# Six local-attention layers on one core: score in two parts, new engine orders, result stored in three groups

## The chip, the cores and the metric

The kernel runs on one core of a Trainium2 chip. The metric is the device time of one execution in microseconds (us), lower is better. A core has five engines with instruction streams of their own: TensorE (PE; its weight loads are listed apart as PEld), VectorE (DVE), ScalarE (ACT), GpSimd (POOL) and SyncE (SP, which here issues the DMAs). They meet only at semaphores.

## What is computed

Input is x, 4 x 512 rows of 128 numbers in float32. First come three blocks (cross attention, a quantised feed-forward, a second attention), which the change doesn't touch. Then come six local layers; each is, cut to what matters:

```
def attn_layer(x, Wqkv, qs, ksc, Wo):
    q, k, v = split(x @ Wqkv, 3)              # 16 heads of 64
    q = rotary(l2norm(q) * qs);  k = rotary(l2norm(k) * ksc)
    sim = q . k * 8, each window of 32 rows against itself and the window before, masked
    return (softmax(sim) @ v) @ Wo
def ffn_layer(x, g, bln, W1, b1, W2, b2):
    a, gate = split(layernorm(x) @ W1 + b1, 2)
    return a * gelu(gate) @ W2 + b2
for i in range(6):
    x = attn_layer(shift_tokens(x), ...) + x
    x = ffn_layer(shift_tokens(x), ...) + x
```

The output is x plus what the six layers make of it.

## The kernel before

`local_layers` cuts the work into halves: a half is 256 rows of one of the four batches in one of the six layers, 48 in all (`HALVES`), numbered h. A half goes through about 43 jobs on TensorE: 12 `project` (two tiles of 128 rows, t, by six column blocks of 512, j; blocks 0 to 3 are q and k, 4 and 5 are v), 8 `turn_qk` (transposes), 2 `score` (one for each group g2 of four head pairs), 4 `turn_p`, 4 `weigh` (probabilities by v), 4 `turn_o`, `project_out`, `turn_mid`, `turn_xn`, three jobs of the first feed-forward layer and `second_layer`. The other engines have theirs: DVE takes sums for the norms (`norms`, L1272), scales q and k (`scale`, L1301), subtracts the maximum (`shift`), divides (`take_o`), adds the residual (`add_attention`, L1348) and does the layer norm; ACT squares and copies projections out of PSUM (`square`, `take_raw`), takes exponentials (`exps`), copies the transposes out and does the gelu, for which it changes its function table twice in each half (`use_gelu` L1541, `use_exp` L1552); POOL does the rotary embedding (`rotate`, L1220 to L1228).

Five halves are in flight at a time. Every engine has a function `work(halves)` that lists its jobs of one step in an order written out by hand: `run(2, score, 0)` is `score` with g2 = 0 of the half that entered two steps before. `all_halves` unrolls eight steps (one layer), loops over the layers 1 to 5, and adds the steps that fill and drain. Each engine does its list in that order and waits where an operand isn't there.

PSUM has eight banks of 512 float32 columns: 0 and 1 hold scores (`PB_S`), 2 and 3 the weighed values (`PB_O`), 7 small sums, and 4 to 6 are a ring of three (`BANKS`) that all other products of TensorE take in turn, in the order of the table `RING`. `ring_free` makes a job wait until the product three places before it has been copied out.

A `score` begins with two matmuls that write the mask (L1642), and then has, for each of the four head pairs, 16 pieces of 32 rows (L1650). One piece is two loads of weights and two matmuls in the instruction stream: a score is 128 weight loads and 128 matmuls. A `weigh` (L1685) is 64 and 64.

At the end, after all halves, TensorE turns the 16 tiles of the result back (L1815, L1816), four ahead at most; DVE adds each to `x_sb` (L1450); and then, in a program block of its own, `store` writes all 1 MB with one DMA (L1824).

Of the kernel before, what the change touches and what calls it, by code (L numbers as in the profile page):

```python
# [948 lines left out]
def local_layers(nc, x_sb, ident, shared, a):  # L949
# [7 lines left out]
    with ExitStack() as ctx:  # L957
# [3 lines left out]
        def sem(name):  # L961
# [9 lines left out]
        RING = [("project", 0, 5), ("project", 1, 0), ("xn",), ("o", 0), ("qk", 0, 2), ("qk", 0, 3), ("gates_0_1",),  # L971
                ("qk", 1, 0), ("gate_2_value_0",), ("qk", 1, 1), ("values_1_2",), ("qk", 1, 2), ("project", 1, 1),
                ("qk", 1, 3), ("project", 1, 2), ("project", 1, 3), ("second_layer",), ("project", 1, 5), ("p", 3),
                ("o", 1), ("project", 0, 0), ("p", 0), ("qk", 0, 0), ("o", 2), ("project", 0, 1), ("p", 1), ("o", 3),
                ("project", 0, 2), ("project", 0, 3), ("project_out",), ("p", 2), ("qk", 0, 1), ("mid",),
                ("project", 0, 4), ("project", 1, 4)]
        BEHIND = [2, 1, 4, 3, 2, 2, 4, 2, 4, 2, 4, 2, 1, 2, 1, 1, 4, 2, 3, 3, 0, 2, 1, 3, 0, 2, 3, 0, 0, 3, 2, 1, 3,
                  1, 1]
# [67 lines left out]
        f_turned, f_done = sem("f_turned"), sem("f_done")  # L1046
# [6 lines left out]
        def half(l, b, u):  # L1053

            return 2 * (B * l + b) + u
# [72 lines left out]
        def _(sp):  # L1128
# [61 lines left out]
            next_layer(L - 1, None)  # L1190

# [53 lines left out]
        def _(dve):  # L1245
# [119 lines left out]

            def normalise(l, b, u):
# [14 lines left out]
                last.then_inc(xn_ready, 1)  # L1381

# [25 lines left out]
            def work(halves):  # L1408
                run = at_half(halves)
                run(1, norms_ready, 1)  # L1410
                run(2, shift, 1)
                run(1, inverse_norms, 1)
                run(3, take_o, 2)
                run(1, scale, 1, 0)
                run(0, norms, 0, 0)
                run(3, take_o, 3)
                run(2, shift, 2)
                run(1, scale, 1, 1)
                run(0, norms, 0, 1)
                run(0, norms, 0, 2)  # L1420
                run(0, norms, 0, 3)
                run(2, take_o, 0)
                run(3, add_attention)
                run(0, norms_ready, 0)
                run(3, statistics)
                run(1, take_v, 0, 4)
                run(0, inverse_norms, 0)
                run(3, normalise)
                run(1, take_v, 0, 5)
                run(0, scale, 0, 0)  # L1430
                run(2, take_o, 1)
                run(0, norms, 1, 0)
                run(0, scale, 0, 1)
                run(3, hidden, 0)
                run(3, hidden, 1)
                run(3, hidden, 2)
                run(2, shift, 3)
                run(0, norms, 1, 1)
                run(1, shift, 0)
                run(0, norms, 1, 2)  # L1440
                run(0, norms, 1, 3)
                run(3, add_ffn)

            all_halves(dve, 4, work)

            for n in range(TILES):
                dve.wait_ge(f_turned, n + 1)
                k = 2 * (n % 4)
                xt = x_sb[:, n, :].rearrange("p (w d) -> p w d", w=2)
                dve.tensor_tensor(xt, xt, ps[:, k:k + 2, 0:DH], ALU.add).then_inc(f_done, 1)  # L1450
            dve.wait_ge(f_done, TILES)

        @block.scalar
        def _(act):
# [99 lines left out]
            def work(halves):  # L1554
                run = at_half(halves)
                run(3, take_qk, 1, 2)
                run(3, take_qk, 1, 3)
                run(2, square, 1, 1)
                run(2, take_raw, 1, 1)
                run(2, square, 1, 2)  # L1560
                run(2, take_raw, 1, 2)
                run(2, square, 1, 3)
                run(4, exps, 3)
                run(2, take_raw, 1, 3)
                run(3, exps, 0)
                run(3, take_v, 1, 5)
                run(2, norm_roots, 1)
                run(4, take_oT, 1)
                run(4, take_p, 3)
                run(1, square, 0, 0)  # L1570
                run(1, take_raw, 0, 0)
                run(3, take_p, 0)
                run(2, take_qk, 0, 0)
                run(3, exps, 1)
                run(4, take_oT, 2)
                run(1, square, 0, 1)
                run(1, take_raw, 0, 1)
                run(3, take_p, 1)
                run(4, take_oT, 3)
                run(1, square, 0, 2)  # L1580
                run(3, exps, 2)
                run(1, square, 0, 3)
                run(1, take_raw, 0, 2)
                run(1, take_raw, 0, 3)
                run(3, take_p, 2)
                run(2, take_qk, 0, 1)
                run(1, norm_roots, 0)
                run(4, variance_root)
                run(2, take_v, 1, 4)
                run(0, use_gelu)  # L1590
                run(1, square, 1, 0)
                run(1, take_raw, 1, 0)
# [293 lines left out]
```

## Time and profile before

| | us |
|---|---|
| median of 3 runs | 2111.31 (2110.09 to 2112.6) |
| the profiled execution | 2111.59 |
| its span, first to last instruction | 2109.4 |
| mean granted TensorE clock, share of full speed | 0.962 |
| first L1619 (the local layers begin on TensorE) | 260.7 |
| `turn_mid` (L1719) of half 0, and of half 47 | 376.0, 2086.2 |

| engine | busy us | share of the span |
|---|---|---|
| PE | 1891.3 | 90% |
| PEld | 1281.3 | 61% |
| DVE | 1395.7 | 66% |
| ACT | 1472.5 | 70% |
| POOL | 1525.3 | 72% |

A matmul's record runs from its start to a modelled end, and records of one engine overlap. What a job costs TensorE is therefore read as the time from its first matmul's start to the next job's first start.

### The profile page before, as it was taken

The page shows a single profiled execution, that of the slowest core. Times are in us where ns is not written, and L with a number is a line of the kernel's source. Part 1 is how long each engine was busy: PE and PEld are TensorE (multiplying, and loading weights), DVE is VectorE, ACT ScalarE, POOL GpSimd, SP SyncE. Part 2 cuts the span into 40 slices and gives each one's busy share as a digit, 9 for nine tenths or more (in the row PEclk, how much of TensorE's full clock was granted, in tenths as well). Part 3 has the DMA queues.
Part 4 walks back from the last instruction along what each step waited for, and adds up shares of the span by engine and source line. Part 5 has one row for each costly group of instructions (what it writes and reads, how often), then busy time and mean ns, then how long its engine had stood idle before and what let it go on. Part 6 is the DMA issues. An engine that isn't in the chain of part 4 may idle for free. (4 is left out here: it accounts for less than half of the span.)

```text
span 2109.4 us, 81580 instructions
## 1 busy us (share of the span) xinstructions
PE 1891.3 (90%) x32022; PEld 1281.3 (61%) x32022; DVE 1395.7 (66%) x3031; ACT 1472.5 (70%) x2923; POOL 1525.3 (72%) x795
## 2 busy tenths in 40 slices
PE   7998547899999998999999999999999999999985
PEld 4666324566666665666666666666666656666663
DVE  3588535677767776766776677767677666677653
ACT  4567468777767776777777777767777767777742
POOL 1389658777877877877777778778777778777730
PEclk8899579999999999999999999999999999999997
DMA  3500001011112111021111121011211101111110
GB/s 93 163 1 1 4 27 30 20 33 31 33 28 83 31 33 29 23 73 38 33 31 34 28 82 31 22 32 31 68 43 33 31 21 33 50 33 28 33 31 21
DMA packets 50223, 80.36 MB, mean 38 GB/s; under 512 B 13179, under 2 KB 35501, under 8 KB 49069
## 3 DMA queue, kind: packets, MB, share of 16 engines
q1 hardware_dynamic: 49149, 73.94, 12.6%
q8 instruction: 269, 4.41, 0.9%
q10 hardware_dynamic: 528, 1.05, 0.2%
q14 instruction: 117, 0.96, 0.1%
q0 software_dynamic: 160, 0.00, 0.0%
HBM read 23.48 MB, written 3.57 MB: 13 GB/s over the span
## 5 line engine op out<-in xcount | busy, mean ns | idle before, releaser
L1220 POOL TENSOR_TENSOR rot<-raw,tab 128x1024 f32<-128x1024 f32 x192 | 452.9, 2359 | 373.2 <-DVE raw L1301 212.2
L1619 PE MATMUL ps_l<-wqkv,xT 128*128 (+1 forms) x1152 | 596.9, 622 | 47.3 <-ACT raw L1468 12.7
L1222 POOL TENSOR_TENSOR raw<-raw,tab 128x1024 f32<-128x1024 f32 x192 | 452.5, 2357 | 15.1
L1272 DVE TENSOR_REDUCE ps_l<-sq 128x8 f32<-128x512 f32 x384 | 260.2, 688 | 96.7 <-ACT sq L1462 96.7
L1462 ACT ACTIVATE sq<-ps_l 128x512 f32<-128x512 f32 x384 | 230.1, 599 | 130.5 <-PE ps_l L1619 128.9
L1619 PEld LDWEIGHTS ps_l<-wqkv,xT 128*128 128x128 f32 x1152 | 191.0, 192 | 186.9 <-issue 106.8
L1627 PE MATMUL ps_l<-ident,rot 128*128 128x128 f32 x1536 | 229.1, 277 | 19.0 <-POOL rot L1228 9.0
L1513 ACT ACTIVATE prT_l<-ps_l 128x512 f32<-128x512 f32 x192 | 114.8, 598 | 181.1 <-PE ps_l L1663 181.1
L1301 DVE TENSOR_TENSOR raw<-raw,ps_l 128x1024 f32<-128x1024 f32 x192 | 232.3, 1210 | 0.3
L1227 POOL TENSOR_TENSOR rot<-rot,raw 128x1024 f32<-128x1024 f32 x96 | 226.0, 2354 | 7.5
L1468 ACT ACTIVATE raw<-ps_l 128x512 f32<-128x512 f32 x384 | 225.9, 603 | 7.7 <-POOL rot L1228 7.7
L1627 PEld LDWEIGHTS ps_l<-ident,rot 128*128 128x128 f32 x1536 | 178.3, 143 | 79.4 <-issue 44.3
L1228 POOL TENSOR_TENSOR rot<-rot,raw 128x1024 f32<-128x1024 f32 x96 | 226.0, 2354 | 0.0
L1685 PE MATMUL ps_l<-v_l,prT_l 64*32 64x65 f32 x6144 | 173.6, 226 | 13.5 <-issue 11.3
L1685 PE MATMUL ps_l<-vs,prT_l 64*32 64x65 f32 x6144 | 168.7, 226 | 12.8 <-issue 12.8
L1710 PE MATMUL ps_l<-oT,lwo 128*128 128x256 f32 x768 | 175.5, 382 | 2.3 <-ACT oT L1520 2.3
L1710 PEld LDWEIGHTS ps_l<-oT,lwo 128*128 128x128 f32 x768 | 146.8, 191 | 42.4 <-issue 21.5
L1318 DVE TENSOR_REDUCE mx_l<-ps_l 128x8 f32<-128x512 f32 x192 | 131.0, 682 | 62.6 <-PE ps_l L1650 62.5
L1685 PEld LDWEIGHTS ps_l<-v_l,prT_l 64*32 64x32 f32 x6144 | 136.3, 106 | 51.3 <-issue 50.6
L1650 PEld LDWEIGHTS ps_l<-kT_l,qT 64*32 64x32 f32 x12288 | 128.2, 105 | 60.6 <-issue 60.2
L1520 ACT ACTIVATE oT<-ps_l 128x512 f32<-128x512 f32 x192 | 114.6, 597 | 71.4 <-PE ps_l L1701 68.1
L1332 DVE TENSOR_TENSOR o_l<-ps_l,den_l 128x512 f32<-128x512 f32 x192 | 132.8, 691 | 45.0 <-PE ps_l L1701 41.3
(227 smaller groups left out, 3525.1 us busy)
## 6 DMA issues: line engine op xcount, KB each, us to landing
vs<-v_l SPq DMA_DIRECT2D x48, 390.0 KB, 3.8
vs<-v_l SPq DMA_DIRECT2D x120, 130.0 KB, 3.4
vs<-v_l SPq DMA_DIRECT2D x48, 260.0 KB, 3.2
wqkv<-in_wqkv SPq DMA_DIRECT2D x6, 1536.0 KB, 8.3
lwo<-in_lwo SPq DMA_DIRECT2D x48, 64.0 KB
vw_flat<-vw_rows SPq DMA_DIRECT2D x4, 616.0 KB
vw<-vw_flat SPq DMA_DIRECT2D x4, 576.0 KB, 4.2
lw<-in_w SPq DMA_DIRECT2D x6, 341.0 KB
```

Of the source, the lines that this page charges most:

```text
L1220: pool.tensor_tensor(w, r, tab[:, u, 2 * k, t:t + 1, :].broadcast_to([P, HEADS, DH]), ALU.mult).then_inc(rot_step, 1)
L1222: pool.tensor_tensor(r, r, tab[:, u, 2 * k + 1, t:t + 1, :].broadcast_to([P, HEADS, DH]), ALU.mult).then_inc(rot_step, 1)
L1227: pool.tensor_tensor(w[:, :, 0, :], w[:, :, 0, :], r[:, :, 1, :], ALU.add)
L1228: pool.tensor_tensor(w[:, :, 1, :], w[:, :, 1, :], r[:, :, 0, :], ALU.add).then_inc(rotated, 1)
L1272: dve.tensor_reduce(n2[:, t, 8 * j:8 * j + 8], sq[:, i % NSQ, :].rearrange("p (h d) -> p h d", d=DH), X_AXIS, ALU.add).then_inc(n2_done, 1)
L1301: dve.tensor_tensor(r, r, inverse, ALU.mult).then_inc(scaled, 1)
L1462: act.activation(sq[:, i % NSQ, :], ring("project", t, j), ACT.Square).then_inc(sq_ready, 1)
L1468: act.activation(raw[:, t, j * BANK:(j + 1) * BANK], ring("project", t, j), ACT.Copy).then_inc(raw_out, 1)
L1619: pe.matmul(ring("project", t, j), xT[:, b, c0:c0 + P], w, start=True, stop=True).then_inc(proj_made if j < 4 else values_projected[t], 1)
L1627: last = pe.transpose(ring("qk", t, g)[:, c * P:(c + 1) * P], rot[:, t, (4 * g + c) * P:(4 * g + c + 1) * P], ident[:, :])
L1685: last = pe.matmul(ps[WIN * g:WIN * g + WIN, PB_O + xy, j * DV:(j + 1) * DV], prT[rows, s % 2, j, WIN * g:WIN * g + WIN], places[xy][g][ro ...
L1710: last = pe.matmul(ring("project_out")[:, 0:HALF], wo[:, c, :], oT[:, c, :], start=(c == 0), stop=(c == PAIRS - 1))
```

## The change

`score` takes an argument `part`: part 0 has the waits, the mask and head pairs 0 and 1; part 1 has head pairs 2 and 3 and tells that the score is done. The lists of DVE, ACT and PE, and with them `RING` and `BEHIND`, are replaced by others of the same jobs (apart from the split); POOL's and SP's lists of the layers stay. The final transposes become `turn_result(g)` and the final additions `add_layers(g)`, for three groups of 8, 6 and 2 tiles, in PSUM banks 0 and 1, 2 and 3, and 0 and 1 again. The first two groups are turned just ahead of the last half's `turn_xn` and added just behind its `normalise`. SP stores each group when it has been added, in the block of the layers; `store` with its block is gone.

```diff
-def local_layers(nc, x_sb, ident, shared, a):
+def local_layers(nc, x_sb, ident, shared, a, out):
...
-        RING = [("project", 0, 5), ("project", 1, 0), ("xn",), ("o", 0), ("qk", 0, 2), ("qk", 0, 3), ("gates_0_1",),
...
+        RING = [("project", 0, 4), ("xn",), ("project", 1, 5), ("p", 3), ("gates_0_1",), ("gate_2_value_0",),
...
+        OUT = ((0, 8, 0), (8, 6, 2), (14, 2, 0))
...
+            for g, (n0, k, _) in enumerate(OUT):
+                sp.wait_ge(f_done, g + 1)
+                sp.dma_start(out.rearrange("b (i p) d -> p (b i) d", p=P)[:, n0:n0 + k, :], x_sb[:, n0:n0 + k, :]).then_inc(stored, 16)
+            sp.wait_ge(stored, 16 * len(OUT))
...
+            def add_layers(g):
+
+                n0, k, bank = OUT[g]
+                dve.wait_ge(f_turned, g + 1)
+                x = x_sb[:, n0:n0 + k, :].rearrange("p n (w d) -> p n w d", w=2)
+                y = ps[:, bank:bank + 2, 0:k * DH].rearrange("p w (n d) -> p n w d", n=k)
+                dve.tensor_tensor(x, x, y, ALU.add).then_inc(f_done, 1)
+
             def normalise(l, b, u):
...
                 last.then_inc(xn_ready, 1)
+                if isinstance(h, int) and h == HALVES - 1:
+                    add_layers(0)
+                    add_layers(1)
...
-            def score(l, b, u, g2):
+            def score(l, b, u, g2, part):
...
-                for j in range(QUAD):
+                for j in range(2 * part, 2 * part + 2):
...
-                last.then_inc(scores, 2)
+                if part == 1:
+                    last.then_inc(scores, 2)
...
+            def turn_result(g):
+
+                n0, k, bank = OUT[g]
+                pe.wait_ge(x_new, 4 * B + 2 * (HALVES - 2 * B) + n0 + k)
+                if g == 0:
+                    pe.wait_ge(shifted, STEPS * HALVES)
+                elif g == 1:
+                    pe.wait_ge(o_out, STEPS * HALVES)
+                else:
+                    pe.wait_ge(f_done, 1)
+                for i in range(k):
+                    b, t = divmod(n0 + i, NT)
+                    pe.transpose(ps[:, bank, i * DH:(i + 1) * DH], xT[0:DH, b, t * P:(t + 1) * P], ident[0:DH, 0:DH])
+                    last = pe.transpose(ps[:, bank + 1, i * DH:(i + 1) * DH], xT[DH:P, b, t * P + 1:(t + 1) * P + 1], ident[DH:P, DH:P])
+                last.then_inc(f_turned, 1)
...
-            pe.wait_ge(x_new, 4 * B + 2 * HALVES)
...
+            turn_result(2)
```

**First place: TensorE, the second score of a half and what follows.** Before, in the loop's body: one projection, the mask, the whole score, and behind it a `turn_p` (L1663) and a `turn_qk` (L1627); a `weigh` stands next.

```order
L1619 MATMUL ps_l<-wqkv,xT 128x512
L31 REGISTER_ALU
L1642 MATMUL ps_l<-wmask,ident_bf_l 128x512 x2
L1650 MATMUL ps_l<-kT_l,qT 32x64 x64
L1659 REGISTER_ALU
L1073 REGISTER_ALU
L1663 MATMUL ps_l<-ident,pr_l 128x128 x4
L1624 REGISTER_ALU
L1627 MATMUL ps_l<-ident,rot 128x128 x4
```

Now, from the mask on (L1655 is the mask, L1663 the score, L1677 `turn_p`, L1639 `turn_qk`, L1714 and L1715 `turn_o`; the score's other 32 pieces follow one more `turn_qk`, and behind them stand a `turn_p` and two projections ahead of the next `weigh`):

```order
L1655 MATMUL ps_l<-wmask,ident_bf_l 128x512 x2
L1663 MATMUL ps_l<-kT_l,qT 32x64 x32
L1673 REGISTER_ALU
L1072 REGISTER_ALU
L1677 MATMUL ps_l<-ident,pr_l 128x128 x4
L1091 REGISTER_ALU
L1639 MATMUL ps_l<-ident,rot 128x128 x4
L1072 REGISTER_ALU
L1714 MATMUL ps_l<-ident,o_l 128x2x64
L1715 MATMUL ps_l<-ident,o_l 128x2x2x32
```

The 64 pieces that stood in one row are now two rows of 32, with four short jobs between them; the first score's two rows have two projections between them.

**Second place: TensorE, from `project_out` to `turn_mid`.** Before (L1710 is `project_out`, L1663 `turn_p`, L1627 `turn_qk`, L1719 `turn_mid`):

```order
L1710 MATMUL ps_l<-oT,lwo 128x256 x8
L1659 REGISTER_ALU
L1069 ISA
L1663 MATMUL ps_l<-ident,pr_l 128x128 x4
L1069 REGISTER_ALU
L1627 MATMUL ps_l<-ident,rot 128x128 x4
L1719 MATMUL ps_l<-ident,xmid 128x128 x2
L1619 MATMUL ps_l<-wqkv,xT 128x512 x3
```

Now (L1724 is `project_out`, L1639 `turn_qk`, L1631 `project`, L1714 and L1715 `turn_o`):

```order
L1724 MATMUL ps_l<-oT,lwo 128x256 x8
L1070 REGISTER_ALU
L1639 MATMUL ps_l<-ident,rot 128x128 x4
L1072 REGISTER_ALU
L1631 MATMUL ps_l<-wqkv,xT 128x512
L1639 MATMUL ps_l<-ident,rot 128x128 x4
L1714 MATMUL ps_l<-ident,o_l 128x2x64
L1715 MATMUL ps_l<-ident,o_l 128x2x2x32
```

A `weigh`, a `turn_qk` and a projection follow before `turn_mid`: seven jobs stand between the two where two stood. Behind `turn_mid` now stand a `turn_p`, the mask and half of the first score, two projections and the other half, and then `turn_xn`; before there were four projections.

**Third place: DVE, the end of the program.** Before:

```order
L1372 TENSOR_TENSOR ps_l<-ps_l,ln_z 128x2
L1374 SCALAR_TENSOR_TENSOR rs<-ps_l,ln_y 128x2
L1379 TENSOR_SCALAR xn_l<-ps_l,ln_mv,rs 128x128 x2
L1392 SCALAR_TENSOR_TENSOR hid<-ps_l,lb,gate 128x256 x2
L1392 SCALAR_TENSOR_TENSOR hid<-ps_l,lb,gate 85x256
L1405 SCALAR_TENSOR_TENSOR xT<-ps_l,lb,xmid 64x256 x2
L1450 TENSOR_TENSOR x_sb<-x_sb,ps_l 128x128 x16
```

Now:

```order
L1387 SCALAR_TENSOR_TENSOR rs<-ps_l,ln_y 128x2
L1392 TENSOR_SCALAR xn_l<-ps_l,ln_mv,rs 128x128 x2
L1377 TENSOR_TENSOR x_sb<-x_sb,ps_l 128x1024
L1377 TENSOR_TENSOR x_sb<-x_sb,ps_l 128x768
L1408 SCALAR_TENSOR_TENSOR hid<-ps_l,lb,gate 128x256 x2
L1408 SCALAR_TENSOR_TENSOR hid<-ps_l,lb,gate 85x256
L1421 SCALAR_TENSOR_TENSOR xT<-ps_l,lb,xmid 64x256 x2
L1377 TENSOR_TENSOR x_sb<-x_sb,ps_l 128x256
```

The sixteen additions of one tile are three of 8, 6 and 2 tiles, and only the last stands behind the last half's xT.

## Rows read from the trace of the kernel before

**Rows 1.** Busy time by stretch, from `turn_mid` of half 0 to that of half 46
```profile
core 0: us, PE busy (x) PEld busy (x) DVE busy (x) ACT busy (x) POOL busy (x), PEclk, DMA share, GB/s
376.00:2057.00 1681.00, 1578.65 (x29500) 1073.44 (x29501) 1161.12 (x2370) 1225.06 (x2435) 1287.68 (x582) 0.99 0.14 37
```

**Rows 2.** `turn_mid`: matmuls, duration in ns min/median/max, first and last start
```profile
L1719 PE MATMUL ps_l<-ident,xmid x96: 269/286/303, 376.0 to 2086.2; 128*128 128x128 f32 x96
```

**Rows 3.** Waits of PE, 376 to 2057 us: us in total, times, longest us
```profile
PE ps_l L1685 <- issue: 24.2, 27, 1.3
PE ps_l L1650 <- issue: 15.0, 13, 1.9
PE ps_l L1719 <- DVE xmid L1348: 12.9, 46, 0.3
PE ps_l L1619 <- issue: 10.5, 4, 2.8
PE ps_l L1663 <- issue: 7.3, 6, 1.5
...
PE ps_l L1627 <- issue: 3.3, 5, 0.9
```

**Rows 4.** Timeline of PE, a projection, a whole score and the weigh behind: start, us
```profile
1021.82 1.02 PE L1619 MATMUL ps_l<-wqkv,xT 128*128 x2
1022.68 0.59 PE L1642 MATMUL ps_l<-wmask,ident_bf_l 128*128 128x512 bf16 x2
1023.21 1.48 PE L1650 MATMUL ps_l<-kT_l,qT 64*32 64x64 f32 x128
1024.62 0.66 PE L1663 MATMUL ps_l<-ident,pr_l 128*128 128x128 f32 x4
1025.11 0.60 PE L1627 MATMUL ps_l<-ident,rot 128*128 128x128 f32 x4
1025.64 0.24 PE L1685 MATMUL ps_l<-v_l,prT_l 64*32 64x65 f32 x1
...
1027.43 0.24 PE L1685 MATMUL ps_l<-v_l,prT_l 64*32 64x65 f32 x1 [0.97 <-issue]
...
1027.67 0.33 PE L1700 MATMUL ps_l<-ident,o_l 128*128 128x128 f32 x1
```

**Rows 5.** Timeline of PE, a weigh that isn't interrupted: its first matmul, the next job's
```profile
1020.54 0.24 PE L1685 MATMUL ps_l<-v_l,prT_l 64*32 64x65 f32 x1
...
1021.33 0.33 PE L1700 MATMUL ps_l<-ident,o_l 128*128 128x128 f32 x1
```

**Rows 6.** DMA from 376 to 2057 us: TensorE's instruction queue, and stores of 130 KB
```profile
q8 instruction: 249, 4.08, 1.1%
...
vs<-v_l SPq DMA_DIRECT2D x115, 130.0 KB, 3.4
```

**Rows 7.** Timeline of PE where the loop over the layers turns
```profile
1114.67 1.98 PE L1619 MATMUL ps_l<-wqkv,xT 128*128 x4 [2.85 <-issue]
```

**Rows 8.** Timeline of PE, `turn_qk` ahead of `turn_mid`
```profile
1036.44 0.60 PE L1627 MATMUL ps_l<-ident,rot 128*128 128x128 f32 x4
1037.34 0.41 PE L1719 MATMUL ps_l<-ident,xmid 128*128 128x128 f32 x2 [0.30 <-DVE xmid L1348]
```

**Rows 9.** Timeline of the end, additions and store
```profile
2100.22 3.25 DVE L1450 TENSOR_TENSOR x_sb<-x_sb,ps_l 128x128 f32<-128x128 f32 x16 [0.37 <-PE ps_l L1816]
...
2103.96 0.40 SPq L1824 DMA_DIRECT2D out<-x_sb  x1
```

**Rows 10.** DMA issues of the page: KB, median us from issue to landing
```profile
out<-x_sb SPq DMA_DIRECT2D x1, 1024.0 KB, 5.1
```

**Rows 11.** Timeline of PE, `turn_mid` and `turn_xn` of the last half
```profile
2086.03 0.41 PE L1719 MATMUL ps_l<-ident,xmid 128*128 128x128 f32 x2 [1.06 <-DVE xmid L1348]
...
2089.50 0.41 PE L1727 MATMUL ps_l<-ident,xn_l 128*128 128x128 f32 x2 [3.06 <-DVE xn_l L1379]
```

**Rows 12.** ScalarE's table loads by line: busy us, mean ns of one, idle before
```profile
L1541 ACT ACT_TABLE_LOAD x48 | 61.6, 1283 | 0.9
L1552 ACT ACT_TABLE_LOAD x48 | 61.6, 1283 | 0.9
```

More of the change, by code:

```diff
@@ L1436, in work @@
[L1436 to L1450, printed above, removed]
@@ L1583, in work @@
[L1583 to L1592, printed above, removed]
-                run(4, take_normalised)
-                run(3, take_oT, 0)
-                run(2, take_qk, 0, 2)
-                run(2, take_qk, 0, 3)
@@ L1604, in _ @@
+                run(3, variance_root)
+                run(0, norm_roots, 1)
+                run(1, take_v, 1, 4)
+                run(2, use_gelu)
+                run(3, take_normalised)
+                run(1, take_v, 1, 5)
+                run(2, take_p, 3)
+                run(3, gates, 0)
+                run(3, gates, 1)
+                run(3, gates, 2)
+                run(3, use_exp)
             act.preload_act_table_set("natural_log_exp_and_others")
-            all_halves(act, 5, work)
+            all_halves(act, 4, work)
@@ L1764, in work @@
                 run = at_half(halves)
[L1765 to L1766 removed]
+                run(2, project, 0, 4)
+                run(2, score, 0, 1)
                 run(4, turn_xn)
[L1768 to L1775 removed]
@@ L1776, in work @@
[L1776 to L1783 removed]
                 run(2, project, 1, 5)
                 run(3, turn_p, 3)
+                run(4, gates_0_1)
+                run(4, gate_2_value_0)
+                run(3, turn_o, 1)
+                run(2, project, 0, 5)
@@ L1786, in work @@
                 run(3, weigh, 2)
-                run(3, turn_o, 1)
                 run(0, project, 0, 0)
-                run(2, score, 1)
+                run(4, values_1_2)
+                run(0, project, 0, 1)
+                run(3, turn_o, 2)
+                run(0, project, 0, 2)
+                run(3, weigh, 3)
+                run(0, project, 0, 3)
+                run(1, turn_qk, 0, 0)
+                run(4, second_layer)
+                run(1, turn_qk, 0, 1)
+                run(2, score, 1, 0)
@@ L1790, in work @@
                 run(2, turn_p, 0)
-                run(1, turn_qk, 0, 0)
-                run(3, weigh, 3)
-                run(3, turn_o, 2)
-                run(0, project, 0, 1)
+                run(1, turn_qk, 0, 2)
+                run(3, turn_o, 3)
+                run(1, turn_qk, 0, 3)
+                run(2, score, 1, 1)
                 run(2, turn_p, 1)
+                run(0, project, 1, 0)
+                run(0, project, 1, 1)
                 run(2, weigh, 0)
-                run(3, turn_o, 3)
@@ L1798, in work @@
-                run(0, project, 0, 2)
-                run(0, project, 0, 3)
+                run(1, turn_qk, 1, 0)
                 run(3, project_out)
+                run(1, turn_qk, 1, 1)
+                run(0, project, 1, 2)
+                run(1, turn_qk, 1, 2)
+                run(2, turn_o, 0)
+                run(2, weigh, 1)
+                run(1, turn_qk, 1, 3)
+                run(0, project, 1, 3)
+                run(3, turn_mid)
                 run(2, turn_p, 2)
-                run(1, turn_qk, 0, 1)
@@ L1819, in store @@
-def store(nc, x_sb, out):
-    with nc.semaphore("stored") as stored, nc.Block() as block:
-        @block.sync
-        def _(sp):
-            sp.dma_start(out.rearrange("b (i p) d -> p (b i) d", p=P), x_sb[:, :, :]).then_inc(stored, 16)
-            sp.wait_ge(stored, 16)
+            turn_result(2)
 def program(nc, a, out):
```

187 lines of the change are left out of this document (86 added, 101 removed), and 4 rows, old and new, of the table RING.

## The prediction

> **What bounds the kernel now.** I read the busy times by stretch first, then TensorE's waits, then its timeline through one half, and last the end of the program. Between the first and the 47th `turn_mid` lie 1681.0 us for 46 halves, 36.54 us each, and TensorE has work in 1578.65 of them at a granted clock of 0.99 [rows 1, 2]. DVE, ACT and POOL have 1161 to 1288 us, 25 to 28 a half [rows 1]. So TensorE is the bound, and what can be won in the layers is time in which it does nothing. The waits tell what that time is: those put down to "issue" are 24.2 us ahead of `weigh` matmuls (27 times), 15.0 within scores, 10.5 ahead of projections, 7.3 and 3.3 ahead of transposes; waits for other engines are small, the largest 12.9 us, 0.28 each half, for DVE's xmid ahead of `turn_mid` [rows 3].
>
> "Issue" means that no semaphore explains it. The rows show where it happens: a whole score in 1.41 us (1023.21 to 1024.62), two short jobs, and then the `weigh` stops for 0.97 us in its middle and takes 2.03 us (1025.64 to 1027.67) [rows 4], where another takes 0.79 [rows 5]. The instruction queue brought 249 transfers of 4.08 MB, 16.4 KB each, while TensorE ran 59,001 loads and matmuls [rows 1, 6]: some 240 of these, with a few register instructions, per transfer. A score is 256 instructions, a whole transfer's worth. I take it that instructions come in blocks of about 256, that the next is sent for when one is begun, and that TensorE stops when it has run a block before the next is there. Two cases give the time of a transfer. A score runs 256 instructions in 1.41 us, and the longest wait in one is 1.9 us: 3.3 in sum [rows 3, 4]. The 256 instructions that end with a `weigh` behind a score are 128 of `weigh` (0.79), 16 of the two short jobs (1.02) and 112 of the score (0.62): 2.43 us, and the mean wait there is 24.2/27 = 0.9: 3.3 again [rows 3 to 5]. **Wherever 256 instructions take less than about 3.3 us, TensorE can run dry.**
>
> The Trainium skill (Runtime: NRT & Kernel Launch, Instruction fetch mechanics) has the 16 KiB block of 256 instructions too, which agrees with the 16.4 KB; it also calls the cost of crossing a boundary "mostly hidden", with which the 0.97 us in rows 4 don't agree. By that rule the split would win nothing; it is the second rival.
>
> **The change, part by part.** All against the profiled execution, 2111.6 us, which stands 0.3 over the median of the runs.
>
> *Score in two parts, weighs spaced.* Now the densest 256 instructions are these. First score: half (0.70), two projections (1.72 by the 0.86 that one takes from start to start [rows 4]), half (0.70): 3.1 us. Second score: half (0.70), `turn_p`, `turn_qk`, `turn_o`, `turn_qk` at about half a microsecond each (1.9), and half (0.70), some 3.3 us. `weigh` behind it: 0.79, two projections and a `turn_p` 2.2, 112 instructions of score 0.6: 3.6 us. Only the first is short, by 0.2 us, and only if a boundary lies there. What goes: 24.2 + 15.0 + 7.3 + 3.3 = 49.8 us of idle time [rows 3]. In start to start time it is more, since the array must fill again: 2.03 - 0.79 = 1.24 for a stop of 0.97 [rows 4, 5], a factor of 1.28, so 64 us. What stays: 0.2 us in each half at the worst, 9 us; in about a third of them, 3. **Gain 61 us**, bounds 0 (the stops have another cause) and 64.
>
> *The loop.* The 2.85 us where the loop turns [rows 7] are four of five such turns in the 10.5 us [rows 3]. The loop stays: nothing gained.
>
> *Two more changes of job in each half.* A split score ends and begins twice. Neither is shown before; the nearest rows are the score, 128 matmuls in 1.41, and the `weigh`, 64 in 0.79 [rows 4, 5]: 2 x 0.79 - 1.41 = 0.17 us for one more beginning, 0.34 a half, 48 halves: **16 us lost**. The lower bound is 0, the upper twice this, 32, if the jobs put in between fill anew as well. The Trainium skill (TensorEngine Tiling (Array Packing), Key Properties) says that changing the tiling mode drains the engine, which speaks against the split; the 0.17 us are what such a change costs here by these rows, so both give the same sign.
>
> *`turn_mid` later.* Behind `project_out` stood two short jobs; the second takes 0.90 us to the start of `turn_mid` [rows 8] where it takes 0.53 elsewhere [rows 4]. Now seven jobs, 4.3 us, cover DVE's addition. 0.37 x 46: **17 us gained**, at least the 12.9 of rows 3.
>
> *Other waits.* TensorE's other waits for DVE and ACT are each smaller than the 12.9 us of rows 3. All orders are new, so these waits go and others come. Between `turn_mid` and `turn_xn` the chain by itself takes 3.47 us [rows 11], and the jobs that now stand there some 4.4 (a transpose job, mask, two half scores, two projections, by rows 4). I take no net change; the bounds are -15 (they vanish) and +30 (0.65 a half, twice what each half lost ahead of `turn_mid`).
>
> *Filling and draining.* The number of steps is the same. `project` 0, 0 comes earlier in a step and `turn_mid` at its end, so a half is longer in flight, and the drain gives back about what the filling takes. I put it at nothing; the bounds, -10 and +15, are a quarter and four tenths of a half's 36.54 us.
>
> *The end.* DVE's 16 additions take 3.25 us and the store starts 0.49 us behind them [rows 9]; it lands after 5.1 [rows 10]. Now the last addition has two tiles, 0.3 to 0.4 us. The last store has 128 KB; transfers of 130 KB landed in 3.4 [rows 6]. 2.9 + 0.4 (no change of block) + 1.7 = **5 us gained**, at least 3, at most 7. The 28 earlier transposes lie in the 3.06 us in which TensorE waits for the last `turn_xn` [rows 11]: in pairs, some 1 us. If they were late, they would cost up to 2 us. The two larger stores are under way 8 us before the last one.
>
> Sum: -61 + 16 - 17 - 5 = -67, so 2111.6 - 67 = **2045 us**. What the measurement of this kernel can tell from no change is about 0.2%, 4 us.
>
> **Rivals.**
>
> 1. *Half of it is given back in small waits (20%).* For it: with TensorE at 35 us a half, POOL's 28 and ACT's 27 us leave less room, and in the ring of three banks each job waits for the copy of the product three places before, which a shorter half brings nearer. Against: no engine but TensorE is busy more than 77% of the stretch [rows 1]. 0.7 us a half are 32: 2077 us.
> 2. *The stops aren't transfers of instructions, or they don't mind the spacing (10%).* Then 61 us stay and the split still costs: 2111.6 + 16 - 17 - 5 = 2106 us. For it: the rule cited. Against: the two sums of 3.3 us.
> 3. *ScalarE's table loads come into TensorE's path (9%); this one is slower.* `use_gelu` now stands right ahead of `take_normalised`, which frees the feed-forward, and `use_exp` right ahead of `take_oT` 1, whose bank `values_1_2` needs. Each load is 1.28 us [rows 12]; before, ACT did other jobs beside both. If both are exposed in each half, 2.57 x 46 = 118 us: 2163. It decides from 67/46 = 1.46 us a half on. Against: from `turn_mid` to the first gates the new order has some 5.8 us of other work on TensorE (the 4.4, `turn_xn`, a projection, a `turn_p`), and the chain with one load in it needs 3.47 + 1.28 = 4.75 [rows 11, 12], with the first load's neighbours still to add.
> 4. *The transfers hid more than they show (7%).* If part of what I call filling also came from them, the half falls to 34 us: about 2015.
>
> **How the numbers follow.** The forecast has 54%, the rivals 20, 10, 9 and 7. The forecast's own bounds are -67 with -9 and +25: 2036 to 2070. The range leaves out rivals 2 and 3, and the outer part of 4: **2020 to 2092**. Faster by over 0.2%: all but rival 3 and a small part between 2 and 3, 0.87; within 0.2%, 0.04; slower 0.09.
>
> **What would show it.** Right: the time from half to half near 35.0 us; PE's waits for "issue" below 15 us in the stretch with the 10.5 of the loop still there; none at `turn_mid`; the last store issued within 1 us of the last xT. Wrong, step by step: stops of about 1 us in scores and weighs still there (rival 2); waits of `project`, `values_1_2` or the gates for ACT summing to over 60 us (rival 3); a half score with its next job costing over 0.9 us; a first `turn_mid` later than 390 us, against 376.0 before.

## The result

The changed kernel takes 2014.86 us (median of four runs, 2007.84 to 2016.6) against 2111.53 us (2110.09 to 2112.6) for the kernel before, run on the same chip: a ratio of 0.9536, with an interval of 0.9513 to 0.956. That is 96.7 us less. The forecast was 2045 us in a range of 2020 to 2092: the direction is right, the gain is half as large again as forecast, and the result lies 5 us under the range.

### The profile page after: what moved, and what is told of

It reads as the page before. It is cut to its first block and busy times, and to the rows that moved or that the text cites. A ratio compares the mean times of both kernels' runs of the same rounds, so it can differ in the third digit from the quotient of the medians.

```text
span 2012.3 us, 81389 instructions
## 1 busy us (share of the span) xinstructions
PE 1873.5 (93%) x31919; PEld 1282.1 (64%) x32022; DVE 1407.5 (70%) x3018; ACT 1453.7 (72%) x2909; POOL 1525.1 (76%) x795
## 5 line engine op out<-in xcount | busy, mean ns | idle before, releaser
L1631 PE MATMUL ps_l<-wqkv,xT 128*128 (+1 forms) x1152 | 606.3, 623 | 39.1 <-issue 18.1
L1631 PEld LDWEIGHTS ps_l<-wqkv,xT 128*128 128x128 f32 x1152 | 188.5, 194 | 125.2 <-issue 86.8
L1639 PE MATMUL ps_l<-ident,rot 128*128 128x128 f32 x1536 | 240.6, 280 | 15.7 <-POOL rot L1233 6.7
L1639 PEld LDWEIGHTS ps_l<-ident,rot 128*128 128x128 f32 x1536 | 176.5, 142 | 101.4 <-issue 69.3
L1480 ACT ACTIVATE raw<-ps_l 128x512 f32<-128x512 f32 x384 | 230.0, 599 | 13.9 <-POOL rot L1233 13.9
L1699 PEld LDWEIGHTS ps_l<-v_l,prT_l 64*32 64x32 f32 x6144 | 133.9, 105 | 113.7 <-issue 113.7
L1514 ACT ACTIVATE qT<-ps_l 128x512 f32<-128x512 f32 x192 | 112.1, 599 | 120.4 <-PE ps_l L1639 117.3
L1663 PEld LDWEIGHTS ps_l<-kT_l,qT 64*32 64x32 f32 x12288 | 135.2, 106 | 90.0 <-issue 89.9
L1724 PE MATMUL ps_l<-oT,lwo 128*128 128x256 f32 x768 | 174.0, 380 | 1.1 <-ACT oT L1532 0.8
L1663 PE MATMUL ps_l<-kT_l,qT 64*32 64x64 f32 x12288 | 167.5, 226 | 2.5 <-issue 2.5
L1699 PE MATMUL ps_l<-v_l,prT_l 64*32 64x65 f32 x6144 | 165.5, 224 | 0.0
L1699 PE MATMUL ps_l<-vs,prT_l 64*32 64x65 f32 x6144 | 161.0, 225 | 0.6 <-issue 0.6
L1724 PEld LDWEIGHTS ps_l<-oT,lwo 128*128 128x128 f32 x768 | 142.2, 190 | 19.0 <-ACT oT L1532 1.0
```

Source lines behind the costliest of these rows:

```text
L1480: act.activation(raw[:, t, j * BANK:(j + 1) * BANK], ring("project", t, j), ACT.Copy).then_inc(raw_out, 1)
L1631: pe.matmul(ring("project", t, j), xT[:, b, c0:c0 + P], w, start=True, stop=True).then_inc(proj_made if j < 4 else values_projected[t], 1)
L1639: last = pe.transpose(ring("qk", t, g)[:, c * P:(c + 1) * P], rot[:, t, (4 * g + c) * P:(4 * g + c + 1) * P], ident[:, :])
L1663: last = pe.matmul(ps[WIN * g:WIN * g + WIN, PB_S + par, c:c + 64], qT[rows, u, 4 * g2 + j, WIN * w:WIN * w + WIN], kT[rows, u, 4 * g2 + j ...
L1699: last = pe.matmul(ps[WIN * g:WIN * g + WIN, PB_O + xy, j * DV:(j + 1) * DV], prT[rows, s % 2, j, WIN * g:WIN * g + WIN], places[xy][g][ro ...
L1724: last = pe.matmul(ring("project_out")[:, 0:HALF], wo[:, c, :], oT[:, c, :], start=(c == 0), stop=(c == PAIRS - 1))
```

## The profile after, and where the time went

The profiled execution took 2014.66 us with a span of 2012.3. The line numbers of the changed kernel are L1631 `project`, L1639 `turn_qk`, L1663 `score`, L1677 `turn_p`, L1699 `weigh`, L1714 and L1715 `turn_o`, L1724 `project_out`, L1733 `turn_mid`, L1760 `turn_xn`, L1766 and L1793 the feed-forward.

I cut both traces at the same four events, the starts of the `turn_mid` of halves 0, 44 and 47 and the beginning of the local layers' work at 260.7 us. These are the busy times by stretch; after a stretch's length and TensorE's busy time stands the number of its matmuls. Of before:

```profile
core 0: us, PE busy (x) PEld busy (x) DVE busy (x) ACT busy (x) POOL busy (x), PEclk, DMA share, GB/s
260.70:376.00 115.30, 76.08 (x1044) 41.02 (x1045) 56.62 (x112) 79.77 (x134) 83.36 (x43) 0.84 0.10 28
376.00:1987.30 1611.30, 1519.88 (x28248) 1031.98 (x28249) 1123.18 (x2289) 1185.55 (x2360) 1256.33 (x569) 0.99 0.14 37
1987.30:2086.00 98.70, 78.50 (x1502) 55.42 (x1502) 47.05 (x106) 48.08 (x91) 31.35 (x14) 0.93 0.08 22
2086.00:2109.40 23.40, 10.75 (x54) 7.01 (x54) 7.53 (x30) 5.03 (x9) 0.00 (x0) 0.73 0.16 45
```

And after:

```profile
260.70:377.10 116.40, 83.82 (x1139) 46.45 (x1143) 63.68 (x123) 70.63 (x138) 94.97 (x49) 0.83 0.10 28
377.10:1919.10 1542.00, 1507.45 (x28161) 1032.60 (x28248) 1134.67 (x2289) 1183.78 (x2358) 1255.34 (x569) 0.99 0.14 39
1919.10:1995.40 76.30, 65.28 (x1404) 49.01 (x1406) 40.85 (x95) 40.75 (x75) 21.44 (x10) 0.98 0.11 29
1995.40:2012.30 16.90, 9.22 (x54) 6.20 (x54) 6.70 (x17) 5.03 (x9) 0.00 (x0) 0.72 0.21 62
```

Read row against row, this is the whole account: filling +1.1 us, 44 halves -69.3, the last three halves -22.4, the end -6.5; together -97.1. (The loads, x28248 against x28249, show that the 44 halves hold the same work; some 90 records of matmuls are missing from the second row of after.) In the 44 halves a half takes 35.05 us instead of 36.62. TensorE's idle time there falls from 91.4 to 34.6 us, and its busy time by 12.4.

**The waits** of TensorE from 377 to 1948 us (45 halves; [rows 3] have 46), in us, times, longest:

```profile
PE ps_l L1631 <- issue: 18.1, 17, 3.8
PE ps_l L1760 <- ACT v_l L1490: 4.4, 1, 4.4
PE ps_l L1663 <- issue: 1.9, 2, 1.1
PE ps_l L1639 <- DVE xmid L1353: 1.8, 6, 0.6
PE ps_l L1639 <- POOL rot L1233: 1.0, 1, 1.0
PE ps_l L1631 <- ACT gate L1560: 0.9, 5, 0.2
```

The stops ahead of a `weigh`, a `turn_p` and a `turn_qk` of [rows 3] are not in the list any more, and those within scores are down from 15.0 to 1.9 us. These 1.9 are two stops, each some 2.5 us behind a turn of the loop. DVE's xmid, 12.9 us ahead of `turn_mid` in [rows 3], doesn't hold it at all: the 1.8 us is ahead of another job. What has grown is the wait of projections for "issue", 10.5 to 18.1 us.

**The loop's turn** is where that is. TensorE's timeline there, as in [rows 7]:

```profile
1076.76 0.86 PE L1663 MATMUL ps_l<-kT_l,qT 64*32 64x64 f32 x64
1077.54 1.13 PE L1631 MATMUL ps_l<-wqkv,xT 128*128 x2
1082.44 2.07 PE L1631 MATMUL ps_l<-wqkv,xT 128*128 x2 [3.77 <-issue]
1084.44 1.53 PE L1663 MATMUL ps_l<-kT_l,qT 64*32 64x64 f32 x64
1085.90 0.69 PE L1760 MATMUL ps_l<-ident,xn_l 128*128 128x128 f32 x2
```

The stop is 3.77 us, where it was 2.85. And the two matmuls behind it take 2.00 us from start to start, the half score 1.46, where the same work took 0.86 (by [rows 4]) and, in the first of these lines, 0.78: TensorE runs at half speed for a while. The stretches say the same; the third number from the end is the granted clock:

```profile
1040.00:1077.00 37.00, 36.48 (x685) 24.98 (x689) 28.10 (x60) 28.80 (x58) 30.72 (x14) 1.00 0.13 33
1082.00:1092.00 10.00, 9.56 (x121) 5.45 (x122) 5.33 (x9) 3.87 (x7) 5.83 (x4) 0.70 0.02 5
```

A mean of 0.70 over 10 us is 6 us at the lower of the two levels, 1.2 GHz, and 4 at 2.4. Before, behind a stop of 2.85 us, the mean of the 10 us was 1.00; behind the turns with stops of 2.62 and 2.52 it was 0.83. After, behind stops of 3.37, 3.77, 3.42 and 3.44 us, it was 0.66, 0.72, 0.66 and 0.70. Three halves in a row with the turn in the middle one, of before and of after:

```profile
1073.60:1109.60 36.00, 34.21 (x642) 23.39 (x642) 25.40 (x53) 26.66 (x54) 28.19 (x13) 1.00 0.12 33
1109.60:1148.60 39.00, 34.59 (x643) 23.41 (x644) 25.77 (x53) 26.82 (x55) 28.12 (x13) 1.00 0.10 27
1148.60:1184.20 35.60, 34.21 (x642) 23.32 (x643) 25.51 (x53) 26.77 (x54) 31.50 (x21) 1.00 0.13 33
```

```profile
1041.20:1075.60 34.40, 33.93 (x642) 23.32 (x643) 25.88 (x53) 26.68 (x54) 28.20 (x13) 1.00 0.14 35
1075.60:1117.20 41.60, 37.16 (x642) 24.21 (x643) 25.84 (x53) 26.89 (x54) 31.40 (x21) 0.92 0.10 26
1117.20:1151.60 34.40, 34.02 (x642) 23.31 (x643) 25.84 (x53) 26.52 (x53) 28.21 (x13) 1.00 0.13 34
```

Over the four turns the half with the turn takes 39.8 us before and 41.8 after, against about 36.2 and 34.4 for its neighbours. A turn costs 3.6 us before and 7.4 after. The first of the 44 halves is long in both, 42.9 and 40.9 us; TensorE waits 4.6 and 4.4 us in it for ACT's v_l. All the others of after take 33.7 to 34.6 us; before they took 34.9 to 38.9, in a pattern that roughly repeats every eight halves.

**The end**, DVE and the queue of the stores:

```profile
1998.65 2.08 DVE L1377 TENSOR_TENSOR x_sb<-x_sb,ps_l 128x1024 f32<-128x1024 f32 x2
1998.79 0.44 PE L1760 MATMUL ps_l<-ident,xn_l 128*128 128x128 f32 x2 [1.95 <-DVE xn_l L1392]
1999.89 10.59 SPq L1194 DMA_DIRECT2D out<-x_sb  x3
2008.22 1.00 DVE L1421 SCALAR_TENSOR_TENSOR xT<-ps_l,lb,xmid 64x256 f32<-64x256 f32 x2 [1.72 <-PE ps_l L1793]
2009.66 0.42 DVE L1377 TENSOR_TENSOR x_sb<-x_sb,ps_l 128x256 f32<-128x256 f32 x1 [0.44 <-PE ps_l L1749]
```

The last addition is 0.42 us instead of 3.25, and the last store is issued at 2010.1 (1999.89 + 10.59, less 0.4 for one issue), 0.9 us behind the last xT. The page gives its landing, which was 5.1 us [rows 10]:

```profile
out<-x_sb SPq DMA_DIRECT2D x1, 128.0 KB, 1.8
```

`turn_xn` starts 3.41 us behind the last `turn_mid`, 3.47 before [rows 11]: the 28 early transposes delay nothing. From the last xT to the end of the program are 3.1 us.

## The experiments

All ratios are to the kernel before, run on the same chip beside them. "Idle" and "busy" are TensorE's over the same 44 halves.

**1. The parts of a score side by side.** The changed kernel, with part 1 of each score directly behind part 0; nothing else is moved.

```diff
                 run(2, project, 0, 4)
-                run(2, score, 0, 1)
...
                 run(2, score, 1, 0)
+                run(2, score, 1, 1)
...
-                run(2, score, 1, 1)
...
                 run(1, score, 0, 0)
+                run(1, score, 0, 1)
```

> The changed kernel with the two parts of each score put back side by side on TensorE (part 1 right behind part 0, nothing else moved; the first score then stands whole at the end of a step, the second whole where its part 0 stood). My theory, that TensorE runs dry where 256 instructions take under 3.3 us: the stops come back in the scores and the weighs behind them, TensorE's waits for issue rise from 18 to some 50 us, the change's 'two more changes of job' (0.27 us for each split as now measured) go, and the kernel takes 2035 to 2050 us, 20 to 35 more than the changed one. Rival (the stops had another cause, and the gain came from the other moves of the orders): only the splits' cost goes, so 1990 to 2005 us, and issue waits stay at 18.

Measured: 2035.31 us, 0.9637 (0.9606 to 0.9669), some 20 us over the changed kernel. The stops within scores are back, where the split had left 1.9 us:

```profile
PE ps_l L1631 <- issue: 19.3, 17, 3.7
PE ps_l L1663 <- issue: 16.4, 14, 1.9
PE ps_l L1766 <- ACT xc L1549: 7.5, 35, 0.3
```

The stops ahead of `weigh` do not come back; the weighs keep their new places. So in the new order the split, with jobs between the parts, removes the score's stops, and something else in the order removes those of the weighs. That this is their spacing fits the sums of the forecast; no run moves the weighs alone. There is a third line that I hadn't thought of: with a score in one piece the feed-forward waits 0.2 us in most halves for ACT's xc. And 3.5 of the 20 us stand ahead of the first `turn_mid` (380.6 against 377.1 us), not in these waits.

**2. The split alone.** The kernel before with only the score in two parts: a projection between those of the first, `turn_p` and `turn_qk` between those of the second.

```diff
-                run(2, score, 0)
+                run(2, score, 0, 0)
                 run(1, project, 1, 3)
+                run(2, score, 0, 1)
...
-                run(2, score, 1)
+                run(2, score, 1, 0)
                 run(2, turn_p, 0)
                 run(1, turn_qk, 0, 0)
+                run(2, score, 1, 1)
```

> The kernel before, with nothing changed but the scores in two parts: between the parts of the first score stands the projection 1,3 that stood behind it, between those of the second the turn_p 0 and turn_qk 0,0 that stood behind it. Theory: the longest stops (up to 1.9 us, within scores) shrink, those in weighs behind the second score less, since the weigh is now nearer to part 1. PE's 49.8 us of issue waits without the loop fall to 20 to 30, the splits cost some 26 us, so the time is 2095 to 2110, a little below the kernel before. If the stops vanish with the split alone: 2075. Rival (no such mechanism): 2111 + 26 = 2137 us.

Measured: 2121.52 us, 1.0044 (1.0025 to 1.0063): slower by 0.4%. The theory had said a little faster, 2095 to 2110, and missed. The waits from 377 to 1948 us:

```profile
PE ps_l L1687 <- issue: 25.4, 32, 1.5
PE ps_l L1643 <- DVE pr_l L1321: 12.2, 33, 1.3
PE ps_l L1721 <- DVE xmid L1348: 12.2, 43, 0.3
PE ps_l L1619 <- issue: 11.1, 4, 2.8
```

Over the 44 halves of each kernel the stops within scores fall from 11.8 to 4.0 us, those ahead of `weigh` (L1687) go from 24.2 to 26.1, and the mask (L1643) now waits for DVE's pr_l in three halves of four, 12.5 us against 5.0. The split by itself does its part of the work and is paid for elsewhere; it needs the rest of the new order.

**3. The old end.** The changed kernel, with all 32 transposes, sixteen additions and one store of 1 MB behind the last xT, as before.

```diff
-                if isinstance(h, int) and h == HALVES - 1:
-                    add_layers(0)
-                    add_layers(1)
...
-            add_layers(2)
+            for n in range(TILES):
+                dve.wait_ge(f_turned, n + 1)
...
+                dve.tensor_tensor(xt, xt, ps[:, k:k + 2, 0:DH], ALU.add).then_inc(f_done, 1)
```

> The changed kernel with the old end: sixteen transposes and additions behind the last xT, and one store of 1 MB in a block of its own. Theory: the end gave 6.5 us (9.5 before, 3.0 now from the last xT to the end of the span), so 2021 us; by my prediction's term 5 us: 2020. Rival: the early transposes and stores disturb the last half, and the old end costs less than 3 us more: below 2018.

Measured: 2018.93 us, 0.9558 (0.9528 to 0.9589), 4.1 us over the changed kernel by the medians. The two intervals overlap, so the medians alone don't settle it. The trace does: from the last `turn_mid` to the end are 23.4 us, as before, against 16.9.

**4. 128 instructions more ahead of the loop.** If instructions come in blocks, what matters is where in the program the dense places lie. The kernel before, with 64 transposes (a load and a matmul each) ahead of its first `turn_qk`, into a bank that nobody reads then; the orders are untouched.

```diff
+                if isinstance(T, int) and T == 0 and g == 0:
+                    for i in range(64):
+                        pe.transpose(ps[:, PB_O, 0:P], ident[:, :], ident[:, :])
                 pe.wait_ge(rotated, T + 1)
```

> The kernel before with 64 transposes (128 instructions) put ahead of the first turn_qk, in a gap of 9 us in which TensorE waits for POOL; they write a bank that nothing else uses yet. The loop's body then lies 128 instructions further on in the stream, and nothing else changes. Theory (blocks of 256 instructions): the stops stay about as many, 8 to 11 a layer and 40 to 80 us in all, but at other instructions: no stop any more at the weigh of 1026.2 us in its half, and new ones at others. Time 2090 to 2135, and the pattern of time from half to half changes. Rival (stops belong to the jobs themselves): same places, same time, 2111.

Measured: 2133.86 us, 1.01 (1.0068 to 1.0132), 19 us slower. The transposes themselves cost nothing: the first `turn_mid` starts at 374.7 us, where it was 376.0. The 44 halves behind it take 1635.1 us instead of 1611.3. The waits from 377 to 1948 us, the matmul behind a turn, and the half with that turn:

```profile
PE ps_l L1653 <- issue: 27.5, 26, 2.0
PE ps_l L1688 <- issue: 25.6, 22, 2.2
PE ps_l L1619 <- issue: 22.4, 4, 5.7
```

```profile
1121.64 2.07 PE L1619 MATMUL ps_l<-wqkv,xT 128*128 x2 [5.74 <-issue]
```

```profile
1113.70:1160.80 47.10, 37.06 (x641) 24.50 (x643) 25.73 (x53) 26.87 (x55) 28.05 (x13) 0.93 0.08 23
```

Over 44 halves the score's stops go from 11.8 to 27.9 us, and they sit in other halves: eight halves in a row, from the 9th on, took 35.1, 35.2, 36.2, 36.6, 40.1, 35.9, 38.2 and 36.3 us before, and 38.1, 35.4, 35.2, 36.9, 46.7, 35.5, 35.3 and 36.7 here. The loop's turn stops TensorE for 5.5 to 5.7 us and not 2.5 to 2.8. Nothing but the place of the instructions was changed. So the stops go with the place. The 23.8 us lost, though, are not theirs: the four halves with a turn take 46.0 to 47.1 us, 27.8 more in sum than before, and the other 40 take 4 us less in sum than before (36.1 us each, without the first, in both kernels). Outside of the turns the shift moved the stops and left their price as it was.

**5. The same in the changed kernel.** As in 4, 64 transposes ahead of its first `turn_qk`.

> The changed kernel, looped, with 64 transposes (128 instructions) ahead of the first turn_qk, as was done to the kernel before, where it cost 19 to 22 us. Theory: no half but the one of the loop's turn changes, since no 256 instructions are dense enough anywhere; the turn itself may cost from 4 to 12 us a time (7.6 now). So 2000 to 2035, and the other halves stay at 34.0 to 34.5. Rival (the changed kernel only sits well): other halves grow, over 2035.

Measured: 2014.97 us, 0.9533 (0.9512 to 0.9555), the same as the changed kernel. A half takes 35.00 us (35.05), the halves without a turn 33.7 to 34.6 as ever, but for the first; a turn's stop is 4.2 to 4.5 us, and its half still takes 41.0 to 42.4. So in these two placements the new order doesn't depend on where its blocks fall. Behind the loop's turn alone is there a stop of over 1 us.

**6. Without the loop, both kernels.** The layers written out, for TensorE, DVE and ACT, so that nothing turns.

```diff
-            for s in range(2 * B):
-                work(known(s))
-            with eng.Fori(1, L) as l:
-                for p in range(2 * B):
-                    work([(l + s // (2 * B), s // 2 % B, s % 2) for s in range(p, p - deep, -1)])
-            for s in range(HALVES, HALVES + deep - 1):
+            for s in range(HALVES + deep - 1):
                 work(known(s))
```

> The changed kernel with the steps of all 52 written out on DVE, ACT and PE instead of a loop over the layers 1 to 5 (POOL and SP keep theirs). Theory: where the loop turns a half takes 42 us and not 34.2, 7.6 us five times, since the next instructions are sent for only then and the clock falls after the stop; written out, these are prefetched like all others. 38 us less: 1977 us. Rival (the turn's cost is in POOL's or other waits of a layer's beginning, as the reload of weights): the halves of 42 us stay, 2010 to 2015.

> The same with the kernel before. Its loop turn costs some 4.2 us, five times: 21 us less. But the blocks of 256 instructions now begin elsewhere in each layer, so that the stops in the scores are those of five different places, and the one place it had was a lucky one (shifted by 128 instructions its halves without the loop's turn took 36.0 us on average, much as before): 2085 to 2110. If the gap to the changed kernel, both unrolled, is over 97 us, the loop hid a part of what the new orders are worth.

Measured: the changed kernel 1959.33 us, 0.9283 (0.9267 to 0.9298); the kernel before 2085.64 us, 0.988 (0.9858 to 0.9903). The first is the fastest version of this study, 56 us under the changed kernel. The theory for it had been 1977: 7.6 us for each of five turns. Its 44 halves (second line: those of the kernel before, unrolled):

```profile
374.40:1865.00 1490.60, 1481.32 (x28161) 1028.27 (x28248) 1131.75 (x2289) 1182.71 (x2358) 1255.65 (x569) 1.00 0.15 40
```

```profile
376.00:1957.90 1581.90, 1506.67 (x28160) 1032.24 (x28249) 1118.13 (x2289) 1186.93 (x2360) 1255.92 (x569) 1.00 0.14 38
```

TensorE is idle for 9.3 us in 1490.6, and every half but the first (39.9) takes 33.7 to 34.0 us. Not one wait for "issue" is listed in them, at the places of the turns or anywhere. In the unrolled kernel before those of weighs and scores are still there (23.7 us ahead of `weigh`, 21.1 in scores, from 377 to 1948 us): the loop doesn't cause them. Writing the loop out takes 51.4 us from the changed kernel in these halves (1542.0 - 1490.6) and 29.4 from the kernel before (1611.3 - 1581.9).

The turns are only part of that. The four halves with a turn give 32.3 us of the 51.4; the other 40 give the remaining 19, some 0.5 us each. In the kernel before the other 40 give 15 of the 29.4. This is what the 1977 had left out. In one such half of the changed kernel most of it stands at three places, above all a `weigh` that takes 0.99 us looped and 0.79 unrolled. But unrolling also removes the register instructions from TensorE's stream (34 in that half with the loop, none without), and no run separates these from the places of the blocks.

**7. The unrolled kernels once more, one thing changed in each.** The unrolled changed kernel with the parts side by side, as in 1; and the unrolled kernel before with the split alone, as in 2. Here no turn disturbs the sums.

> The changed kernel unrolled (1959 us, TensorE without a stop for instructions) and the two parts of each score side by side again. Nothing of a loop's turn or of a lucky place is left in the comparison. Theory: stops in scores and what follows, 30 to 50 us of issue waits, less the splits' cost: 1975 to 1990. Rival (what the split won lay in the loop's turn): 1935 to 1950.

> The kernel before, unrolled (2086 us, 51 us of issue waits), with the scores in two parts with one or two of its own jobs between. Theory: the two parts' spacing takes away the stops within scores (21 us of waits, 27 from start to start) but leaves those in the weigh behind, and the splits cost 26: 2075 to 2095, no clear gain; the split pays only with an order that spaces the weighs too. Rival (the split by itself is the gain): 2060 or less.

Measured: 1991.34 us, 0.9427 (0.9396 to 0.9457), 32 us over the unrolled changed kernel; and 2093.66 us, 0.9909 (0.9884 to 0.9935), 8 us over the unrolled kernel before. Their 44 halves:

```profile
380.20:1894.60 1514.40, 1481.19 (x28162) 1025.79 (x28249) 1128.87 (x2289) 1173.61 (x2358) 1255.46 (x569) 1.00 0.15 39
```

```profile
373.20:1967.80 1594.60, 1524.66 (x28161) 1029.81 (x28250) 1118.22 (x2289) 1188.31 (x2360) 1255.80 (x569) 1.00 0.14 37
```

With the new order, taking the parts apart changes the busy time by 0.1 us (1481.19 to 1481.32) and the idle time from 33.2 to 9.3. With the old order the same split adds 18.0 us of busy time (1506.67 to 1524.66) and takes only 5.3 off the idle (75.2 to 69.9). What a split costs differs between the two orders; which of the jobs around it makes the difference wasn't tried. The first theory had been 1975 to 1990, missed by 1 us; the second, 2075 to 2095, held.

**8. Four layers instead of six.** To see what part of the gain lies outside of the layers, both kernels leave out local layers 4 and 5 (their output is that of four layers).

```diff
-        HALVES = 2 * B * L
+        HALVES = 2 * B * 4
...
-            with eng.Fori(1, L) as l:
+            with eng.Fori(1, 4) as l:
```

> The changed kernel with four local layers, not six (layers 4 and 5 are left out; the weights' shapes stay). Two layers of 280.4 us fewer: 1453 us. Together with the next one it tells what the filling, the drain and the end give apart from the layers: theory 28 us (22 of them fill and drain, 6.5 the end), so the difference of the two kernels is 97 - 25 = 72 us. Rival (the drain's 22 us are an artefact of where turn_mid stands in a step, and the layers give all): 97 x 4/6 = 65 or less.

> The kernel before with four local layers (layers 4 and 5 are left out). Two layers of 293.0 us fewer: 1525 us.

Measured: 1450.44 us (1441.88 to 1451.93) and 1527.57 us, 77.1 us apart where six layers give 96.7. Two layers carry 19.6 us, so by a straight line four carry 39 and some 38 us stand outside. The line by the medians is coarse, as the runs of the changed kernel with four layers spread by 10 us. By the spans of the four traces, 97.1 us apart with six layers and 75.0 with four, two layers carry 22.1, and 31 stand outside. Cut as above, the 75.0 us are -46.1 in the 28 halves from the first `turn_mid` on, -22.5 in the last three, -6.8 at the end and +0.3 in the filling. The last three halves take 77.4 against 99.9 us here, 76.3 against 98.7 with six layers, 74.7 against 103.4 unrolled: that gain doesn't go with the number of layers.

## Why the prediction came out as it did

**The stops for instructions (-61): the mechanism held, and nearly the size.** In the trace's list of waits for the 44 halves, without the loop's turns, those for "issue" fall from 48.7 to 6.0 us, at 1.28 for the start to start time some 55 us. That they go with the place of the instructions and not with the kinds of the jobs is shown by run 4, where 128 instructions in front move them to other halves; that they mind how close such jobs stand, by 1 and 7, where the parts side by side bring back the score's stops alone. Rival 2, with 10%, falls. The 3.3 us for a block are an estimate from two cases, which no run measured by itself. The Trainium skill's rule (Runtime: NRT & Kernel Launch, Instruction fetch mechanics) that crossings are "mostly hidden" is so in the unrolled changed kernel, with 9.3 us of idle time of any kind, and not in the kernel before.

**Two more changes of job (+16): true of the old order, less in the new.** In the old order, unrolled, the split comes with 18.0 us more busy time, in the new one with 0.1. My sum priced the beginning of a part alone, and that price is right: a half score takes 0.79 us, twice that is 0.17 over a whole one. But the 0.1 is not the whole price: by the factor of 1.28, 23.9 us less idle time should have taken some 7 us off the busy time too, and it didn't, so an estimate for the new order is up to 7 us. What the neighbours of a part gain or lose wasn't measured.

**`turn_mid` later (-17): right.** No wait for xmid is left ahead of `turn_mid` in the 44 halves; its 12.5 us of idle time in the 44 halves are gone, and with the start behind each wait (0.37 x 44, by [rows 8]) that is some 16 us.

**Other waits (0): mis-sized.** In the same halves TensorE's waits for DVE and ACT, xmid aside, were 5.0 (pr_l), 4.6, 4.1 (v_l) and 3.7 us (kT_l), 17.4 in the list; now 6.5 are listed (4.4 for v_l, 1.2 for xmid in another job, 0.9 for gate). That is 11 us gained, near my outer bound of 15. Rival 1, small waits that give half of it back (20%), went the wrong way: the room that POOL and ACT have was enough. Rival 3, table loads in TensorE's path (9%), didn't come either: ahead of the gates and projections 0.9 us of waits for ACT's gate are listed.

**The loop ("stays: nothing gained"): wrong.** It lost some 15 us, 3.8 at each of four turns, by a longer stop, by the clock behind it, and at two of the turns by a second stop of 0.83 and 1.10 us in the next score. I took the 2.85 us as a property of the turn. It depends on where the turn falls in the program (2.8 us before, 5.7 with 128 instructions in front, 3.4 to 3.8 in the changed kernel, 4.2 to 4.5 with them in front), and behind each of these stops of over 3 us the granted clock was down.

So the layers came out near the forecast, 35.05 us a half where I had "near 35.0", but with three terms off by some 10 to 16 us, which partly cancel: -55 - 16 - 11 + 15 are -67, and with up to 7 for the split -60, against -69.3 in the trace. So 2 to 9 us of the gain there have no term, and that the layers came out so near is in part luck. The waits for "issue", which I wanted below 15 us in the stretch, are 20.0, and 14.0 of these are the four turns.

**Filling and draining (0, bounds -10 and +15): this is the step that failed**, with -21.3 us, two thirds of the whole miss. I argued that the drain gives back what the filling takes. The counts of loads show that work did move: 98 more are done ahead of the first `turn_mid` (1045 to 1143) and 96 fewer in the last three halves (1502 to 1406). By job that is a `weigh`, six `turn_qk`, four projections and a `turn_o` more in the filling, less a `turn_p`, and the same jobs fewer in the drain. But the filling takes hardly longer, 116.4 us after and 115.3 before, since TensorE was busy for only 76.08 of these and is now for 83.82. Work moved into the filling fills holes; taken out of the drain it shortens it.

How the 22.4 us of the drain divide is an estimate. TensorE's busy time there falls by 13.2 us. The moved jobs cost 7.7 us in the filling; the granted clock over the drain rose from 0.93 to 0.98, which is worth at most some 5 (98.7 x 0.07 less 76.3 x 0.02). Another 9.2 us were idle time. Some 2 of them are stops for instructions (3.1 us listed before, 1.1 after), and these belong to the first term, whose 46 halves reach into the drain.

Rival 4 had the number, about 2015 at 7%, but not the reason: it took every half to 34 us. The halves without a turn did come to 34.2, but with the turns a half is 35.05. That the gain stands in the drain is shown, with four layers as well as with six; no run moves single jobs there.

The range was also narrower than its own terms. Their outer bounds add up to -64 - 17 - 15 - 10 - 7 = -113, so to about 1999 us. The forecast's own -9 was never worked out from them, and the range ended at 2020.

**The end (-5): right.** -6.5 in the trace, -4.1 between the medians of run 3, within the bounds of 3 and 7. The last store landed in 1.8 us, where the nearest row had led me to 3.4.

## What to carry to other kernels

Find the places where an in-order engine runs through 256 instructions in less time than a block takes to arrive (here an estimate of 3.3 us), and put jobs of few, long instructions there; a shift of the program by half a block tells in one run whether an idle time marked "issue" is of this kind. Price a loop's turn by the whole half around it, clock included, and try the loop written out before tuning an order around it: here that was worth 56 us, more than half of what the whole change was. And split the account into filling, steady part and drain from the start: a busy time that moves from a stretch where the engine is the bound to one where it isn't is a gain, however equal the counts.

## What the hardware showed that I had not expected

- The stop where a loop turns isn't a fixed price. For the same loop over the same work it was 2.5 to 2.9 us in the kernel before, 5.5 to 5.7 with 128 instructions in front, 3.4 to 3.8 in the changed kernel and 4.2 to 4.5 with them in front. Written out, there is none.
- Behind stops of 3.2 to 5.7 us the granted clock was 0.66 to 0.83 over the next 10 us in every turn looked at; behind those of 2.5 to 2.85 it was 0.83 or 1.00. In the changed kernel a turn costs 7.4 us, of which the stop is only half.
- A change of place by 128 instructions made the kernel before 1% slower, all of it in the halves where the loop turns, and left the changed one as it was.
- In the changed kernel without the loop TensorE worked in 99.4% of 1490.6 us. Open stays what makes its busy time there 25.4 us shorter than in the unrolled kernel before: the slower start behind each stop explains some 14, by an estimate (0.28 of the 49.6 us of stops); for the rest no run has a cause.
